# A selective-scan block with a gated attention behind it: the convolution of two channel tiles moved from TensorE to ScalarE and GpSimd, B's rows issued by ScalarE, and two sets of attention buffers behind the last scan

## The edit

Channel tiles 0 and 2 keep their convolution on TensorE. For tiles 1 and 3, ScalarE writes the first tap plus bias into `us` and the three other weighted taps into a ring of two buffers (`cA`, `cB`), and GpSimd adds each to `us` (`cv`). The diagonal matrices of these two tiles go. The DMA of B's rows moves from SyncE's queue to ScalarE's, issued six slots ahead rather than four. In the epilogue the score, probability, mixed and transposed tiles of even and odd row tiles lie in two sets of buffers, and the order of the pieces lets the next row tile's scores start before the output of the one before is done. The transposed mixed tile has a buffer of its own there (`mixT`). In the prologue and the epilogue VectorE does the modulation (`p_h`, `l_h`) in GpSimd's place. The table of pieces is laid out anew for all engines (left out here, some 300 lines).

```diff
+LOCAL = (1, 3)
+ONPE = (0, 2)
+CRING = 2
-BLEAD = 1
+BLEAD = 6
 def alone(pieces):
-    order = {"S": -4, "E": -3, "PT": 0, "PV": 3, "M": 4, "OT": 5, "FOa": 6, "FO": 6}
+    order = {"S": 0, "E": 4, "PT": 5.5, "PV": 8, "M": 8.4, "OT": 12, "FOa": 15.2, "FO": 16.5}
...
+        heads = (prob, probT, mixed, probT, attn[:], mxs[:], rsum[:])
+        tails = []
+        for n in range(2):
+            v0, v1, v2 = [v[:, n].rearrange("p j t -> p (j t)") for v in (hst, dtb, dub)]
+            tails.append((v0[:, 0:L], v0[:, L:2 * L].rearrange("p (k t) -> p k t", k=NT),
+                          v1[:, 0:L].rearrange("p (k c) -> p k c", k=NT),
+                          v1[:, L:2 * L].rearrange("p (k t) -> p k t", k=NT),
+                          v2[:, 0:HD], v2[:, HD:HD + 4], v2[:, HD + 4:HD + 7]))
+        def room(seg, i):
+            return (1, *heads) if seg != "epilogue" else (2, *tails[i % 2])
...
-            def core(b, r, seg):          # SyncE: the rows of B
-                to = ahead(b, r, BLEAD * J, seg)
...
+            def fetch(b, r, seg):         # ScalarE: the rows of B
+                to = ahead(b, r, BLEAD, seg)
+                if (r + BLEAD) % J or to is None:
+                    return
+                b, i = to[0], to[1] // J
+                wait_apart(act, (s_bst, 16 * done(b, 4, i // NS)), (s_in, done(b, SLOTS, J * (i - BROWS) + J - 1)))
+                act.dma_start(brow[:, i % BROWS, :],
+                             b_d[(i // NS) % 2, i % NS:i % NS + 1, :].partition_broadcast(P)
+                             .rearrange("p a t -> p (a t)")).then_inc(s_brow[i % BROWS], 16)
             def core(b, r, seg):
                 decay(b, r, seg)
+                fetch(b, r, seg)
...
+            def weigh_tap(b, s, j, k):
+                g = 3 * (len(LOCAL) * s + LOCAL.index(j)) + k - 1
+                need(act, s_cv, done(b, 12 * len(LOCAL), g - CRING))
+                act.activation(tap[:, g % CRING, :], upad[:, j % 2, k:k + UL], ACT.Copy,
+                               scale=convw[s // 2][:, j, k:k + 1]).then_inc(s_tap, 1)
+            def cA(b, s, j, *_):
+                act.wait_ge(tk_["U"], done(b, 16, 4 * s + j))
+                need(act, s_dm, done(b, 16, 4 * s - 1))
+                need(act, s_y0, done(b, 4, s - 1))
+                act.activation(us[:, j, :], upad[:, j % 2, 0:UL], ACT.Identity, bias=vecs[s // 2][:, 0, j:j + 1],
+                               scale=convw[s // 2][:, j, 0:1])
+                weigh_tap(b, s, j, 1)
+            def cB(b, s, j, *_):
+                weigh_tap(b, s, j, 2)
+                weigh_tap(b, s, j, 3)
...
+            def cv(b, s, k, *_):
+                g, j = 3 * len(LOCAL) * s + k, LOCAL[k // 3]
+                pool.wait_ge(s_tap, done(b, 12 * len(LOCAL), g))
+                if k % 3:
+                    pool.wait_ge(s_cv, done(b, 12 * len(LOCAL), g - 1))
+                pool.tensor_tensor(us[:, j, :], us[:, j, :], tap[:, g % CRING, :], ALU.add).then_inc(s_cv, 1)
...
             def S(b, s, i, bk, tn, seg):
+                n, prob, _t, _m, _x, _a, mxs, _r = room(seg, i)
                 dve.wait_ge(pe_["S"], done(b, 8, i))
-                if i:
-                    dve.wait_ge(pe_["PT"], done(b, 8, i - 1))
+                if i >= n:
+                    dve.wait_ge(pe_["PT"], done(b, 8, i - n))
+                elif seg == "epilogue":
+                    dve.wait_ge(s_turn, B * SLOTS)
```

More of the change, by code:

```diff
@@ L116 @@
[L116 to L129, removed]
@@ L215 @@
[L215 to L229, removed]
-POOL
[L231 to L236, removed]
+ 0|  /  /  / W:0.3 yT:3.0-
@@ new lines @@
+ 1| yT:3.1- / yT:3.2- yo:3.0- / yo:3.1- / yo:3.2-
+ 2| yo:3.3- Z:0.0 / Y0:0 / Z:0.1 Va:1.0 / V:1.0
+ 3| l_T.0- Z:0.2 /  / l_T.1- / U:1.2
+ 4| l_T.2- / l_T.3- / l_lg- U:1.3 / q.0- q.1-
+ 5| q.2- / q.3- /  / Va:1.2 q.4-
+ 6|  / V:1.2 /  / U:2.0
+ 7| q.5- /  / q.6- / q.7- q.8-
+ 8| q.9- / q.10- /  / Xa:1
+ 9|  / X:1 / D:1.0 D:1.1 /
+10| D:1.2 / q.11- / q.12- /
+11|  / q.13- / U:2.1 /
+12|  / Z:0.3 / q.14- /
+13| q.15- q.16- / C:1 q.17- q.18- /  /
+14| W:1.0 D:1.3 / q.19- / W:1.1 / q.20-
+15| W:1.2 / q.21- /  / W:1.3
@@ new lines @@
+16|  /  /  / yT:0.0
+17|  / q.22- / yo:0.0 / yT:0.1
+18| Y0:1 q.23- / Va:2.0 /  / V:2.0
+19|  / q.24- / yT:0.2 q.25- /
+20| q.26- yo:0.1 / q.27- / q.28- /
+21| U:2.2 /  / q.29- / q.30-
+22| U:2.3 / q.31- q.32- /  / yo:0.2
+23| Va:2.2 / V:2.2 /  / U:3.0
+24| Z:1.0 /  /  / U:3.1
+25| q.33- / q.34- / Xa:2 / X:2
+26|  / D:2.0 D:2.1 /  / q.35- q.36-
+27| W:2.0 / q.37- q.38- / q.39- / W:2.1 q.40- q.41-
+28|  / C:2 q.42- / D:2.2 / q.43-
+29| q.44- /  / yo:0.3 Z:1.1 /
+30| D:2.3 q.45- /  / W:2.2 / q.46- Z:1.2
@@ new lines @@
+31| q.47- /  / q.48- / q.49-
+32| W:2.3 / Z:1.3 q.50- /  / q.51- yT:1.0
+33| q.52- q.53- yo:1.0 /  / q.54- / yT:1.1 Y0:2
+34|  / Va:3.0 q.55- /  / V:3.0
+35| q.56- / q.57- / q.58- / U:3.2 yT:1.2
+36|  / yo:1.1 / q.59- q.60- / q.61- q.62-
+37| q.63- a_T.0- a_T.1- / a_T.2- a_T.3- S.0- /  / PT.0- PV.0- yo:1.2
+38| OT.0- S.1- / FOa.0- FO.0- PT.1- /  / PV.1- S.2-
+39|  / OT.1- U:3.3 FOa.1- /  / FO.1- PT.2-
+40| S.3- /  / PV.2- / Va:3.2
+41| V:3.2 Z:2.0 / OT.2- /  / Z:2.1
+42|  / FOa.2- FO.2- PT.3- /  / PV.3-
@@ new lines @@
+43| S.4- Xa:3 X:3 OT.3- D:3.0 / W:3.0 / D:3.1 / FOa.3-
+44|  / FO.3- /  / PT.4-
+45| PV.4- / D:3.2 / W:3.1 / D:3.3
+46| S.5- / yo:1.3 / OT.4- / C:3 Z:2.2
+47| FOa.4- / FO.4- /  /
+48| PT.5- / W:3.2 PV.5- /  / W:3.3 Z:2.3 OT.5-
+49|  /  / S.6- / FOa.5-
+50| FO.5- PT.6- / PV.6- S.7- Y0:3 / OT.6- / yT:2.0
+51| FOa.6- / FO.6- PT.7- / PV.7- yo:2.0 / OT.7-
+52|  / FOa.7- FO.7- /  / yT:2.1
+53| yT:2.2 yo:2.1 /  /  /
+54| Z:3.0 /  / Z:3.1 / Z:3.2
+55|  /  / Z:3.3 /
+56|  / p_T.0+ p_T.1+ /  / p_T.2+
+57| p_T.3+ / U:0.0+ U:0.1+ /  / yo:2.2
@@ new lines @@
+58| Va:0.0+ /  /  /
+59| V:0.0+ U:0.2+ /  / U:0.3+ / Va:0.2+
+60|  /  /  / V:0.2+ yo:2.3
+61|  /  / Xa:0+ X:0+ / D:0.0+
+62| W:0.0+ D:0.1+ /  / D:0.2+ / W:0.1+ U:1.0+
+63| C:0+ D:0.3+ /  / U:1.1+ / W:0.2+
+ACT
+ 0|  / U:1.1 W:0.2 /  / W:0.3
+ 1|  /  /  /
+ 2| YE:3- / Z:0.0 / l_n.0- V:1.0 /
+ 3| Z:0.1 / l_n.1- / Z:0.2 l_T.0- / cA:1.1
+ 4|  / U:1.2 l_T.1- / l_T.2- l_T.3- l_sq- /
+ 5| cB:1.1 l_ge- U:1.3 /  /  /
+ 6|  / cA:1.3 /  /
+ 7| V:1.2 / cB:1.3 /  / U:2.0
+ 8|  /  / sl:1 /
+ 9|  / X:1 /  / D:1.0
@@ new lines @@
+10| D:1.1 /  / sp:1.0 / D:1.2
+11|  /  / sp:1.1 /
+12|  / Z:0.3 / sp:1.2 / U:2.1
+13|  / zs:0 /  /
+14| C:1 / D:1.3 / W:1.0 W:1.1 /
+15| sp:1.3 / W:1.2 /  /
+16|  / W:1.3 /  /
+17|  /  /  / YE:0
+18|  / cA:2.1 /  /
+19| V:2.0 /  /  / cB:2.1
+20|  /  /  /
+21|  /  / U:2.2 /
+22| U:2.3 /  / cA:2.3 /
+23|  /  / cB:2.3 /
+24|  /  / V:2.2 U:3.0 / Z:1.0
+25| U:3.1 / sl:2 /  /
+26| X:2 /  / D:2.0 / D:2.1
+27| sp:2.0 / W:2.0 /  /
+28| W:2.1 sp:2.1 /  /  / C:2
+29|  / D:2.2 / sp:2.2 /
+30| Z:1.1 /  / D:2.3 /
@@ new lines @@
+31| W:2.2 / sp:2.3 / Z:1.2 /
+32|  / W:2.3 / Z:1.3 / zs:1
+33|  /  / YE:1 /
+34| cA:3.1 /  /  /
+35|  / V:3.0 / cB:3.1 /
+36| U:3.2 /  /  /
+37|  / a_T.0- a_T.1- a_T.2- a_T.3- / E.0- PT.0- /
+38| OT.0- /  / E.1- / PT.1-
+39| OT.1- / U:3.3 / E.2- /
+40|  / cA:3.3 / PT.2- /
+41| cB:3.3 V:3.2 /  / Z:2.0 /
+42| OT.2- / Z:2.1 /  / E.3- PT.3- sl:3
+43|  / X:3 OT.3- /  / D:3.0 W:3.0
+44| sp:3.0 / D:3.1 / E.4- /
+45| PT.4- sp:3.1 /  / D:3.2 / W:3.1
+46| D:3.3 sp:3.2 /  /  / OT.4-
+47|  / E.5- C:3 / Z:2.2 sp:3.3 /
@@ new lines @@
+48| PT.5- /  / W:3.2 /
+49| W:3.3 / Z:2.3 / OT.5- zs:2 YE:2 / E.6-
+50| PT.6- /  /  / OT.6-
+51|  /  / E.7- / PT.7-
+52| OT.7- /  /  /
+53|  /  /  /
+54| p_n.0+ /  / p_n.1+ / Z:3.0
+55|  /  /  / Z:3.1
+56| Z:3.2 Z:3.3 / p_xn.0+ p_T.0+ / p_T.1+ / p_xn.1+
+57|  / p_T.2+ p_T.3+ /  / U:0.0+ zs:3
+58|  / U:0.1+ cA:0.1+ /  / cB:0.1+
+59|  /  / V:0.0+ / U:0.2+
+60| U:0.3+ / cA:0.3+ /  / cB:0.3+
+61| V:0.2+ / sl:0+ /  / X:0+
+62| D:0.0+ W:0.0+ / sp:0.0+ D:0.1+ / sp:0.1+ /
+63| D:0.2+ W:0.1+ / U:1.0+ sp:0.2+ C:0+ / D:0.3+ / sp:0.3+
@@ L237 @@
+POOL
+ 0| dm:0.3 /  /  /
+ 1|  /  / yo:2.3- /
+ 2| yo:3.0- / yo:3.1- / yo:3.2- / yo:3.3-
+ 3| l_pw- / l_h.0- l_h.1- /  / l_h.2- l_h.3-
+ 4| cv:1.0 / l_rn- cv:1.1 /  /
+ 5|  / cv:1.2 /  /
  6|  /  /  /
- 7|  / l_rn- dg:2.0 /  /
+ 7| cv:1.3 / cv:1.4 / cv:1.5 /
  8|  /  /  /
  9|  /  /  /
[L241 to L247, removed]
+10| dg:2.0 /  /  / ad:1.0
+11|  /  /  /
+12|  / ad:1.1 dm:1.0 / dm:1.1 /
@@ L248 @@
+13|  /  / dg:2.2 / ad:1.2
+14|  /  /  /
+15|  / ad:1.3 / dm:1.2 /
+16| dm:1.3 /  /  /
 17|  /  /  /
-18|  /  /  /
-19|  /  /  / yo:0.0
+18| yo:0.0 /  /  /
+19|  /  / cv:2.0 / cv:2.1
 20|  /  /  /
[L252 to L255, removed]
+21|  /  /  /
+22|  /  /  /
+23|  / yo:0.1 cv:2.2 / cv:2.3 / cv:2.4
+24|  /  /  / cv:2.5 dg:2.4
 25|  /  /  /
-26|  / ad:2.0 /  /
-27|  /  / dm:2.0 / ad:2.1
+26|  /  /  / yo:0.2 ad:2.0
+27|  /  /  /
 28|  /  /  /
-29| yo:0.2 /  /  /
@@ L261 @@
-30|  /  / yo:0.3 / dm:2.1
-31| ad:2.2 dm:2.2 / ad:2.3 /  /
+29| ad:2.1 /  / dm:2.0 / yo:0.3
+30| ad:2.2 / dm:2.1 / dm:2.2 /
+31|  /  / ad:2.3 /
 32| dm:2.3 /  /  /
 33|  /  /  /
[L265 to L294, removed]
```

(217 more changed lines are left out.)

255 lines of the change are left out of this document (54 added, 201 removed).

## The program it belongs to

```python
h = _layernorm(x) * (1 + ca) + sa
xn = layernorm(h) * norm_g + norm_b
# _mamba, once on xn and once on flip(xn):
xz = einsum("bld,ed->ble", x, Win);  u, z = split(xz, 2)
uc = conv_general_dilated(pad(u), convw, feature_group_count=512) + convb   # 4 taps per channel
u = silu(uc)
dtr, Bm, Cm = split(einsum("bld,ed->ble", u, Wx), [16, 32])
dt = softplus(einsum("blr,dr->bld", dtr, Wdt) + bdt)
h = exp(dt_t * A) * h + (dt_t * u_t) * B_t      # 1024 steps, 512 channels, 16 states
y_t = einsum("bdn,bn->bd", h, C_t)
y = (y + u * Dp) * silu(z);  out = y @ Wout.T
# then
x = x + ga * (h + y_fwd + y_bwd)
h = _layernorm(x) * (1 + cb) + sb
rw = gating(h)                                   # 16 experts per token
q, k, v = sum over experts of rw * (h @ proj_e)
attn = softmax(causal(q k^T / 8)) v
x = x + gb * sum over experts of (attn * rw_e) @ o_proj_e
```

## Baseline

| what | before |
|---|---|
| time, median of 3 runs | 4856.55 us (4850.55 to 4857.78) |
| time of the profiled execution | 4866.79 us |
| span of the profile | 4864.0 us |
| busy in the span: PE, DVE, POOL, ACT | 4260.7 (88%), 4196.1 (86%), 3536.7 (73%), 2956.2 (61%) us |
| `binp` products started in 2000 to 2600 us | 271, and a batch has 256: 567 us a batch |
| POOL idle before `binp` until a row of B had come, same 600 us | 20.8 us, 6 times |
| start of the last batch's attention part (first score tile) | about 4740 us |

### Its profile

One profiled execution on the slowest core, in us unless ns is written; L12 is line 12 of the kernel. 1 busy time (PEld: TensorE's weight loads), 2 busy tenths in 40 slices (PEclk: granted clock), 3 DMA queues, 4 the chain that ended last, 5 costly groups with the idle time before them and its releaser, 6 DMA issues. The chain is left out here.

```text
span 4864.0 us, 72555 instructions
## 1 busy us (share of the span) xinstructions
PE 4260.7 (88%) x22704; PEld 3139.7 (65%) x22704; DVE 4196.1 (86%) x5936; ACT 2956.2 (61%) x5136; POOL 3536.7 (73%) x2993
## 2 busy tenths in 40 slices
...
GB/s 75 37 40 42 44 57 41 63 41 62 45 47 53 54 53 41 51 56 49 52 46 62 42 55 48 46 55 55 53 40 50 53 52 48 53 50 47 41 30 17
DMA packets 149157, 236.35 MB, mean 49 GB/s; under 512 B 19592, under 2 KB 70792, under 8 KB 147376
## 3 DMA queue, kind: packets, MB, share of 16 engines
...
## 5 line engine op out<-in xcount | busy, mean ns | idle before, releaser
L1448 POOL TENSOR_TENSOR binp<-dub,brow 128x512 f32<-128x512 f32 x2048 | 2574.7, 1274 | 849.0 <-DVE hst L1673 694.4
L1297 ACT ACTIVATE dec<-dtb,aneg 128x512 f32<-128x512 f32 x2048 | 1398.0, 689 | 982.1 <-DVE hst L1673 974.9
L1073 PE MATMUL hT<-ident,hst 128*128 128x128 f32 x8192 | 1281.8, 286 | 354.7 <-DVE acc L1653 312.5
L1073 PEld LDWEIGHTS hT<-ident,hst 128*128 128x128 f32 x8192 | 983.1, 146 | 833.4 <-DVE hst L1673 450.7
L1673 DVE TENSOR_TENSOR_SCAN hst<-dec,carry,binp 128x512 f32<-128x512 f32 x1024 | 1292.1, 1276 | 153.0 <-ACT dec L1297 90.4
L1673 DVE TENSOR_TENSOR_SCAN hst<-dec,binp 128x512 f32<-128x512 f32 x1024 | 1232.8, 1218 | 176.5 <-POOL binp L1448 70.3
L1653 DVE SCALAR_TENSOR_TENSOR acc<-hT,ct,acc 128x512 f32<-128x512 f32 x1536 | 1125.4, 733 | 64.2 <-PE hT L1073 59.8
L1011 PE MATMUL side<-wexp,h2T 128*128 128x192 f32 x3800 | 715.5, 335 | 16.2 <-DVE bufh L1604 12.7
L1011 PEld LDWEIGHTS side<-wexp,h2T 128*128 128x128 f32 x3800 | 629.3, 195 | 50.5 <-DVE bufh L1604 26.7
L900 PE MATMUL side<-upad,cdiag 128*128 128x512 f32 x1024 | 478.7, 598 | 4.1 <-issue 3.1
L1277 ACT ACTIVATE wgt<-hT,ct 128x512 f32<-128x512 f32 x512 | 344.8, 673 | 24.0 <-PE hT L1073 23.1
...
## 6 DMA issues: line engine op xcount, KB each, us to landing
brow<-b_scratch SPq DMA_DIRECT2D x512, 256.0 KB, 3.2
...
hyt<-partial_scratch SPq DMA_DIRECT2D x128, 128.0 KB, 2.9
...
```

The source lines that it names most:

```text
L1073: mm = pe.transpose(hT[hbank(q)][:, j * P:(j + 1) * P], hst[:, i % 2, j, t * P:(t + 1) * P], ident[:])
L1297: act.activation(dec[r % DRING][:], dtb[:, s % 2, j, :], ACT.Exp, scale=aneg[s // 2][:, j, n:n + 1]).then_inc(s_dec, 1)
L1448: pool.tensor_tensor(binp[:, r % RING, :], dub[:, s % 2, j, :], brow[:, i % BROWS, :], ALU.mult)\
```

## Expected

VectorE (553 of 600 us busy) and TensorE (545) share the limit; 4857 less 120 (batches), 28 (tail) and 5 (prologue) gives about 4705 us. Predicted 4710, with 4640 to 4790 holding it 8 times in 10.

## On the chip

Slower: a run takes 0.6% more time than it did.

The changed kernel took 4886.33 us (median of 5 runs, 4876.24 to 4889.02) beside 4856.55 us before on the same chip: a ratio of 1.006, 95% interval 1.0046 to 1.0075. It is slower, by 30 us. The profiled execution's span is 4884.5 us; the profiled execution of the kernel before, at 4866.79 us, was some 10 us above its median, so differences of the two traces come out some 10 us less.

What follows compares the result with a forecast made beforehand.

Steps and rivals of the forecast that it cites:

- Its frame: Steady stretch: VectorE's work stays, about 523 us of a 567 us batch; any gain comes from its 44 us idle.
- the 15 us a batch, 120 over eight: Steady stretch: net gain expected from local tiles and the moved fetch of B's rows, 120 us over eight batches.
- each engine's added work: Per local tile: 2.05 us more on ScalarE, three 1.27 us GpSimd sums; ScalarE near 68%, GpSimd near 82%, under VectorE.
- pairs of ScalarE operations between decays: Steady stretch: named as a cost against the gain, with no size given.
- TensorE's relief: Convolution: half the diagonal matmuls go, 30 us of TensorE a batch; halves ScalarE's 142.7 us idle, read as delaying decays.
- B's rows: Fetch: rows no longer queue behind SyncE's other waits, which cost GpSimd 20.8 us in the 600 us stretch.
- The strongest way to the other side: Late decays add 2.05 us for 64 tiles, 131 us; sums delay inputs by up to half that; near 5020; slower 0.05.
- The tail: Last batch's attention: two sets of buffers overlap the chains, 124 us to about 95, a gain of 28 us.
- The prologue: Prologue: VectorE's modulation there saves perhaps 5 us.

## Looking back

### Why the prediction was wrong

**The direction.** The forecast was 4710 us, 147 us faster; measured were 4886 us, 30 us slower. Its frame was sound: VectorE sets the pace in the steady stretch and the gain had to come from its idle time. That time went the other way, from 48.1 to 60.6 us a batch.

**The step that failed** is the 15 us a batch, 120 over eight, that the two tiles convolved on ScalarE and GpSimd (the local tiles) and the moved fetch of B's rows were to give back. In its place the eight batches took 82 us more by the spans. The step took each engine's added work as load against that engine's share (82% for GpSimd, 68% for ScalarE), and set against the gain only pairs of ScalarE operations between decays, without a price. What the change adds is new waits between engines that run their lists strictly in order. Before, GpSimd waited for ScalarE only for softplus and, for 1.5 us in six batches, the normalised tokens, and ScalarE never for GpSimd's inputs. Now GpSimd waits for taps (130.6 us in all) and ScalarE, at the fetch, for inputs (19 us a batch), while VectorE needs both at each scan.

**The main cause of the outcome** is this coupling in the first eleven steps of each batch (a step is four scans, a batch has 64), where the new table also packs the normalisation, the gating and the local taps together: VectorE idles 22.2 us there after 11.9, and this is 10.3 of the 12.5 us by which its idle time grew in a batch. The chain runs so: ScalarE waits at the fetch for an input of GpSimd, so the gating's logits come late; TensorE's logit matmuls hold up the transposed states, these ScalarE's taps, these GpSimd's sum and these the input of the next scan. Issuing the fetch one slot later, with nothing else changed, brought the kernel from 4886.3 to 4854.3 us, the time of the kernel before; it is the largest part that one change takes back. One sum of GpSimd that stands three slots ahead of its tap cost 39 us with the gating spread out (4904.4 to 4865.4 us). With the gating packed, moving it gave 7 us, not clear of noise, as VectorE then waits for the logits in the same microseconds. The packed gating by itself is not it: spread out alone the kernel took 4904.4 us, and with VectorE's gating alone three slots later 4958.7 us. Nor is the added work as such the whole of it: with gating spread, sums in order and the later fetch together the kernel took 4860.4 us with all of that work in it, and the first batch, which has the local tiles but no gating of another batch beside them, took 518.2 us after 523.9.

**TensorE's relief** was told rightly in kind, and its worth to VectorE too large. The forecast read VectorE's waits for decays as mostly ScalarE held by the convolution's results. ScalarE's idle time for them fell from 142.7 to 18.6 us, more than by half, but VectorE's wait for decays in 600 us only from 18.1 to 12.1. And VectorE's wait for transposed states rose from 4.9 to 11.9 us. The diagonal matmuls shrank by 232 us and TensorE's busy time only by 150 (4260.7 to 4110.2). The granted clock in the steady stretch fell from 0.98 to 0.94, and the state transposes alone took 31 us more.

**B's rows.** GpSimd's waits for them, 20.8 us in 600 before, are gone, as forecast, and brought nothing that shows: its inputs came later after (VectorE's wait for them 9.3 us in 600 after 6.3). GpSimd had run ahead with slack of its own, 549 us of waiting for scans in six batches; that the wait for rows lay in that slack is read from these waits, and no run shows it by itself.

**The strongest way to the other side** as named, ScalarE's bursts laying 2.05 us on VectorE for each of 64 tiles, is not what happened: VectorE's waits for decays fell. Two of its clauses were right in part. The wait before each row's DMA was the dear one (32 us by the later fetch), but it reached VectorE through the logits and not through the decays: with the later fetch VectorE's wait for logits fell from 40.1 to 6.4 us in six batches, and that for decays from 69.5 only to 66.1. And GpSimd's sums did delay inputs, through the one that stood ahead of its tap.

**The tail** was right in mechanism and too small: 28 us forecast from 124. It became 74 us, and with one set of buffers and the old order put back the kernel took 44 us more. Besides the overlap, TensorE's granted clock rose from 0.78 to 0.95 in it, and its busy time fell from 84.6 to 62.1 us, which the forecast did not count. The prologue gave 7.7 us where 5 were forecast; no run shows VectorE's modulation alone.

**The sum**, forecast and measured (by the spans): tail and prologue -33 and -62; the eight batches -120 and +82.

**What stays open.** The kernel with the fetch one slot later (4854.3 us) keeps the tail's gain of some 50 us and is no faster than before, so a batch is still 8 us longer. 4.8 us of idle time more are in steps 0 to 10 and 5.4 in the last ten steps, where the next batch's first taps and its preparation stand; no run took these apart. Nor did one part the local tiles from the new table: with all four tiles convolved on TensorE in that table the kernel took 5058.9 us, but pieces had to be placed anew for it. The lower granted clock of TensorE (0.95 from 800 to 4400 us with the later fetch, 0.97 before) may have a share as well; no run holds it apart.
